# Flamingo block on one core: feed-forward rows transposed by DMA from f16 parts, phase loops written out

**Profile.** How to read it: one execution, slowest core, us unless ns; L and a number is a source line. 1 busy time by engine, 2 the same in 40 slices (tenths; PEclk the granted TensorE clock), 3 DMA queues, 4 the chain that set the end, 5 groups by cost and what they waited for, 6 DMA issues and landing times. The chain is left out here.

```text
span 453.5 us, 8142 instructions
## 1 busy us (share of the span) xinstructions
PE 400.8 (88%) x2374; PEld 213.4 (47%) x2374; DVE 298.8 (66%) x706; ACT 231.8 (51%) x421; POOL 96.2 (21%) x96
## 2 busy tenths in 40 slices
PE   1798508999989999989999989998999999999993
PEld 1455302354543553443544534435566566566553
DVE  5678502877856858747768567615969779778661
ACT  2183205666554566546655655765734444443440
POOL 8429380332060060150230400001011011001000
PEclk9998956999998999999999999999999999999999
DMA  7386039412031030030120210000001101101111
GB/s 202 75 193 154 23 96 328 149 58 68 22 100 31 0 117 13 22 119 0 36 85 20 78 53 3 0 1 0 3 1 46 46 0 46 46 0 46 48 46 49
DMA packets 31239, 27.48 MB, mean 61 GB/s; under 512 B 5936, under 2 KB 30688, under 8 KB 31216
## 3 DMA queue, kind: packets, MB, share of 16 engines
q1 hardware_dynamic: 31072, 27.08, 20.0%
q0 software_dynamic: 144, 0.12, 0.2%
HBM read 16.32 MB, written 9.02 MB: 56 GB/s over the span
## 5 line engine op out<-in xcount | busy, mean ns | idle before, releaser
L606 ACT ACTIVATE probs<-st_bank 103x512 f32<-103x512 f32 (+1 forms) x192 | 105.4, 595 | 64.9 <-PE st_bank L925 64.1
L785 DVE TENSOR_REDUCE neg_max<-mx_bank 128x2 f32<-128x308 f32 x256 | 105.0, 470 | 48.5 <-PE mx_bank L910 48.2
L925 PE MATMUL st_bank<-q_stack,k_stack 128*103 128x512 f16 (+1 forms) x192 | 71.6, 401 | 17.1 <-DMA q_stack<-neg_max_t 14.9
L910 PE MATMUL mx_bank<-k_stack,q_stack 126*128 (+1 forms) x256 | 69.5, 306 | 8.6 <-DMA q_stack<-q_scratch 6.5
L939 PE MATMUL pv_bank<-probs,v_cur 128*32 128x512 f32 x512 | 69.7, 617 | 0.3 <-ACT probs L606 0.3
L132 POOL TENSOR_TENSOR var_eps<-mean_var,eps 128x4 f32<-128x4 f32 x16 | 3.2, 201 | 285.6 <-DVE mean_var L151 285.6
L1435 ACT ACTIVATE n_silu<-n_gate_bank 128x512 f32<-128x512 f32 x48 | 28.6, 597 | 58.5 <-PE n_gate_bank L1526 58.4
L910 PEld LDWEIGHTS mx_bank<-k_stack,q_stack 126*128 126x128 f16 x256 | 21.7, 99 | 66.1 <-DVE neg_max L785 40.9
L1486 DVE SCALAR_TENSOR_TENSOR n_hidden<-n_up_bank,n_silu 128x512 f32<-128x512 f32 x48 | 32.8, 684 | 26.4 <-PE n_up_bank L1526 26.2
L925 PEld LDWEIGHTS st_bank<-q_stack,k_stack 128*103 (+3 forms) x192 | 24.0, 129 | 43.0 <-DMA q_stack<-neg_max_t 15.3
L1540 PE MATMUL n_down_bank<-w_d,n_h_hi 128*128 128x256 f16 x192 | 42.9, 273 | 0.9 <-DVE n_h_lo L1466 0.9
(11 more groups left out here) (123 smaller groups left out, 543.4 us busy)
## 6 DMA issues: line engine op xcount, KB each, us to landing
q_stack<-q_scratch SPq DMA_DIRECT2D x48, 128.0 KB, 2.6
out_dram<-x_sb SPq DMA_DIRECT2D x7, 512.0 KB, 2.9
x_sb<-in_x_dram SPq DMA_DIRECT2D x1, 2560.0 KB, 10.2
q_scratch<-q_hi SPq DMA_DIRECT2D x16, 128.0 KB, 3.8
q_scratch<-q_lo SPq DMA_DIRECT2D x16, 128.0 KB, 2.5
v_cur<-v_all SPq DMA_DIRECT2D x16, 103.0 KB
x_sb<-in_x_dram SPq DMA_DIRECT2D x3, 512.0 KB, 5.7
ctx<-in_ctx_t_dram SPq DMA_DIRECT2D x4, 308.0 KB, 5.1
```

What stands on the lines that cost most here:

```text
L606: act.activation(probs[0:n, i % (2 * ST_PER_GROUP), :], st_bank[i % 2][0:n, :], ACT.Exp, scale=EXP_SCALE).then_inc(exp_done, 1)
L785: dve.tensor_reduce(neg_max[:, t, 2 * p:2 * p + 2], mx_bank[m % 3][:, 0:PAIR_KEYS].rearrange("q (r k) -> q r k", r=2), AX.X, ALU.max, nega ...
L910: pe.matmul(mx_bank[m % 3][:, 0:PAIR_KEYS], q_stack[0:MAX_ROW, parity, p, P * t:P * t + P], k_stack[0:MAX_ROW, p // HALF_PAIRS, b, p % HAL ...
L925: pe.matmul(st_bank[i % 2][0:m, :], k_stack[:, p // HALF_PAIRS, b, p % HALF_PAIRS, ROWS * tile:ROWS * tile + m], q_stack[:, parity, p, :], ...
```

**Starting point.**

| what | before |
|---|---|
| device time, three runs | 454.60 / 456.33 / 456.36 us |
| profiled execution: span | 453.5 us |
| TensorE busy over the span | 400.8 us (88%) |
| VectorE / ScalarE busy | 298.8 / 231.8 us |
| feed-forward phase, first matmul to end of span | 313.7 to 453.5 us |
| f32 transposes in it (n_xt_bank, L1516) | 56, 7.5 us busy |
| read-outs xt_hi (L1421) / xt_lo (L1461) | 14 at 594 ns / 14 at 684 ns |

**Computes.**

```python
x = x + jnp.tanh(g_xattn[0]) * _L0_xattn_ref(_layernorm(x, axis=-1), ctx_1024, mask_BxS2_bk0, ...)
x = x + jnp.tanh(g_ffn[0]) * _L0_ffn_ref(_layernorm(x, axis=-1), w_gate, w_up, w_down)

def _L0_ffn_ref(x, w_gate, w_up, w_down):      # weights int32, times 1/127
    gate = jnp.einsum('bsd,hd->bsh', x, wg)    # d = 256, h = 768
    up = jnp.einsum('bsd,hd->bsh', x, wu)
    h = jax.nn.silu(gate) * up
    return jnp.einsum('bsh,dh->bsd', h, wd)
```

**Patch.** VectorE still writes the normalised rows `xh` in f32. ScalarE now turns the whole `xh` of a chunk into `xs_hi` (f16, 128x1024) and VectorE the remainder into `xs_lo`. SyncE issues eight DMA transposes per chunk, four of `xs_hi` and then four of `xs_lo`, each from 128x256 f16 into `xt_hi` or `xt_lo`. TensorE loses its transposes and starts a chunk when the eight DMAs have landed. The two PSUM banks `xt_bank` are gone. All engines' chunk loops of this phase are written out instead of a loop over pairs of chunks. Stores of finished rows stand behind the transposes in SyncE's order.

```diff
@@ -1336,6 +1336,8 @@
         return sem("n_" + name, st)
 
     waiter = f_sb("waiter", [P, 1])
+    xs_hi = f_sb("xs_hi", [P, TILES, DIM], F16)
+    xs_lo = f_sb("xs_lo", [P, TILES, DIM], F16)
     silu = f_sb("silu", [P, 2, CHUNK])
     hidden = f_sb("hidden", [P, 2, CHUNK])
     h_hi = f_sb("h_hi", [P, 2, HT, CHUNK], F16)
...
@@ -1345,7 +1347,6 @@
     def bank(name):
         return st.enter_context(nc.psum_tensor("n_" + name, [P, 512], F32))
 
-    xt_bank = [bank(f"xt_bank{i}") for i in range(2)]
     gate_bank = [bank(f"gate_bank{i}") for i in range(2)]
     up_bank = [bank(f"up_bank{i}") for i in range(2)]
     down_bank = [bank(f"down_bank{i}") for i in range(2)]
...
@@ -1376,21 +1378,31 @@
         return 3 if first(c) else 2
 
     def loop(engine, chunk):
-
-        chunk(0, 0)
-        with engine.Fori(0, (CHUNKS - 2) // 2) as i:
-            for j in range(2):
-                chunk(2 * i + 1 + j, 1 - j)
-        chunk(CHUNKS - 1, (CHUNKS - 1) % 2)
+        for c in range(CHUNKS):
+            chunk(c, c % 2)
 
     with nc.Block() as block:
 
         @block.sync
         def _(sp):
-            with sp.Fori(0, CHUNKS - 1) as c:
-                sp.wait_ge(y_done, 2 * c + (2 + Y_CREDIT))
-                rows = bass.ds(TILES * c, TILES)
-                sp.dma_start(out_rows[:, rows, :], x_sb[:, rows, :]).then_inc(stored, 16)
+            def turn_x(n, parity):
+
+                if not (isinstance(n, int) and n < 2):
+                    sp.wait_ge(up_psum, HT * (n - 1))
+                for xs, done, xt, turned in ((xs_hi, xs_hi_done, xt_hi, xt_hi_turned),
+                                             (xs_lo, xs_lo_done, xt_lo, xt_lo_turned)):
+                    sp.wait_ge(done, n)
+                    for i in range(TILES):
+                        sp.dma_start_transpose(xt[:, parity, :, P * i:P * i + P], xs[:, i, :]).then_inc(turned, 16)
+
+            def chunk(c, parity):
+                if not (isinstance(c, int) and c == CHUNKS - 1):
+                    turn_x(c + 1, 1 - parity)
+                if not first(c):
+                    sp.wait_ge(y_done, 2 * c + Y_CREDIT)
+                    rows = bass.ds(TILES * (c - 1), TILES)
+                    sp.dma_start(out_rows[:, rows, :], x_sb[:, rows, :]).then_inc(stored, 16)
+            loop(sp, chunk)
 
             for u in range(2):
                 sp.wait_ge(y_done, 2 * (CHUNKS - 1) + u + 1 + Y_CREDIT)
...
@@ -1402,23 +1414,19 @@
         def _(pool):
 
             pool.sem_inc(pool_step, 2)
-            with pool.Fori(0, CHUNKS - 1) as c:
+            for c in range(CHUNKS - 1):
                 inverse_deviation(pool, c + 1, stats_done, pool_step, var_eps, mean_var, eps, minus_half, rstd)
 
         @block.scalar
         def _(act):
 
-            act.sem_inc(xt_hi_done, DT)
-
             act.mul(out_gate[:], ffn_gate[:], WEIGHT_SCALE / HIDDEN_SCALE).then_inc(gate_ready, 1)
 
-            def x_high(n, parity):
-                for t in range(DT):
-                    act.wait_ge(xt_psum, DT * n + t + 1)
-                    if not (isinstance(n, int) and n < 2) and t == 0:
-
-                        act.wait_ge(up_psum, HT * (n - 1))
-                    act.activation(xt_hi[:, parity, t, :], xt_bank[t][:, :], ACT.Copy, scale=X_SCALE).then_inc(xt_hi_done, 1)
+            def x_high(n):
+                act.wait_ge(normed, n + 1)
+                if not first(n - 1):
+                    act.wait_ge(xt_hi_turned, 16 * TILES * (n - 1))
+                act.activation(xs_hi[:], xh[:], ACT.Copy, scale=X_SCALE).then_inc(xs_hi_done, 1)
 
             def high(c, parity, h):
                 act.wait_ge(hidden_done, HT * c + h + 1)
...
@@ -1437,7 +1445,7 @@
                     if h >= 1:
                         high(c, parity, h - 1)
                     if h == turn(c) and not (isinstance(c, int) and c == CHUNKS - 1):
-                        x_high(c + 1, 1 - parity)
+                        x_high(c + 1)
                 high(c, parity, HT - 1)
             loop(act, chunk)
 
...
@@ -1447,19 +1455,24 @@
 
             for done in (stats_step, stats_done, normed):
                 dve.sem_inc(done, 1)
-            dve.sem_inc(xt_lo_done, DT)
-
             def chunk_stats(n):
                 row_stats(dve, n, x_sb, stats, mean_var, stats_step, stats_done, normed, waiter)
 
             def chunk_norm(n):
-                normalise_rows(dve, n, x_sb, xh, mean_var, rstd, pool_step, xt_psum, normed)
-
-            def x_low(n, parity):
-                for t in range(DT):
-                    dve.wait_ge(xt_hi_done, DT * n + t + 1)
-                    dve.scalar_tensor_tensor(xt_lo[:, parity, t, :], xt_bank[t][:, :], X_SCALE, xt_hi[:, parity, t, :],
-                                             ALU.mult, ALU.subtract).then_inc(xt_lo_done, 1)
+                dve.wait_ge(pool_step, 2 * n + 2)
+                if not first(n - 1):
+                    dve.wait_ge(xs_lo_done, n - 1)
+                for t in range(TILES):
+                    last = dve.tensor_scalar(xh[:, t, :], x_sb[:, TILES * n + t, :], mean_var[:, t, 0:1],
+                                             rstd[:, t:t + 1], ALU.subtract, ALU.mult)
+                last.then_inc(normed, 1)
+
+            def x_low(n):
+                dve.wait_ge(xs_hi_done, n)
+                if not first(n - 1):
+                    dve.wait_ge(xt_lo_turned, 16 * TILES * (n - 1))
+                dve.scalar_tensor_tensor(xs_lo[:], xh[:], X_SCALE, xs_hi[:],
+                                         ALU.mult, ALU.subtract).then_inc(xs_lo_done, 1)
 
             def low(c, parity, h):
                 dve.wait_ge(h_hi_done, HT * c + h + 1)
...
@@ -1496,7 +1509,7 @@
                     if h in (start, start + 1) and not first(c):
                         residual(c - 1, h - start)
                     if h == turn(c) and not last_chunk:
-                        x_low(c + 1, 1 - parity)
+                        x_low(c + 1)
                 low(c, parity, HT - 1)
                 if last_chunk:
                     for u in range(2):
...
@@ -1505,17 +1518,6 @@
 
         @block.tensor
         def _(pe):
-            def x_transposes(n):
-                if not first(n):
-                    pe.wait_ge(normed, n + 1)
-                for t in range(DT):
-                    if not first(n):
-
-                        pe.wait_ge(xt_lo_done, DT * n)
-                    for i in range(TILES):
-                        last = pe.transpose(xt_bank[t][:, P * i:P * i + P], xh[:, i, P * t:P * t + P], ident[:])
-                    last.then_inc(xt_psum, 1)
-
             def gate_up(c, parity, h):
                 if not (first(c) and h < 2):
 
...
@@ -1543,16 +1545,13 @@
                 last.then_inc(down_psum, 1)
 
 
-            pe.sem_inc(xt_psum, DT)
-
             def chunk(c, parity):
                 last_chunk = isinstance(c, int) and c == CHUNKS - 1
-                pe.wait_ge(xt_hi_done, DT * c + DT)
-                pe.wait_ge(xt_lo_done, DT * c + DT)
+                if not first(c):
+                    pe.wait_ge(xt_hi_turned, 16 * TILES * c)
+                    pe.wait_ge(xt_lo_turned, 16 * TILES * c)
                 for h in range(HT):
                     gate_up(c, parity, h)
-                    if h == turn(c) and not last_chunk:
-                        x_transposes(c + 1)
                     if h in (1, 2) and not first(c):
                         down(c - 1, 1 - parity, h - 1)
                 if last_chunk:
```

More of the change, by code:

```diff
@@ L1357, in feed_forward_narrow @@
     normed = f_sem("normed")
-    xt_psum = f_sem("xt_psum")
-    xt_hi_done = f_sem("xt_hi_done")
-    xt_lo_done = f_sem("xt_lo_done")
+    xs_hi_done = f_sem("xs_hi_done")
+    xs_lo_done = f_sem("xs_lo_done")
+    xt_hi_turned = f_sem("xt_hi_turned")
+    xt_lo_turned = f_sem("xt_lo_turned")
     gate_psum = f_sem("gate_psum")
```

**Effect.** Slower: a run takes 11.1% more time than it did.

The changed kernel took 506.70 us (median of four runs, 505.99 to 507.01) against 456.35 us before (454.60 to 456.57): 1.111 times as long, 95% interval 1.108 to 1.114. The profiled execution spans 502.9 us against 453.5.

A forecast was written before the change was run, and what follows sets the result against it. The prediction took TensorE to bound the feed-forward phase: 456.3 - 6.5 (f32 transposes removed) + 8.4 (stalls in six chunks) + 6.0 (first chunk) = 464.2 us, given as 464 us, range 452 to 484.

The forecast's parts named there:

- What the change removes: In the feed-forward phase TensorE loses its f32 transposes, 0.93 us per chunk, seven times: 6.5 us less.
- Where the new path runs: In a middle chunk ScalarE has `xs_hi` at 367.3, `xs_lo` follows about 1.3 us later, SyncE issues eight transposes.
- The queue's time per transpose: On SyncE's queue each transpose takes 0.65 us, against 0.42 for a plain copy; six chunks stall 8.4 us in sum.
- What was priced at nothing: Straight loops, the feed-forward chunk loops written out on all engines, were taken to add no time.
- The named way to the other side: A transpose costs SyncE's queue no more than a plain copy; middle chunks don't stall, the first costs 4.2 us: 454.0 us.

**Why the prediction was wrong.**

The direction was right and the size was not: 464 us were forecast with a range of 452 to 484, and 506.7 were measured. The main cause of the measured outcome is the time that each DMA transpose holds SyncE's queue, 1.25 us, eight times per chunk; 10.2 us of issue and the landing of the last do not fit into the 6.4 us between the high part's readiness (367.0) and the chunk's earliest start (373.35). TensorE waits 40.4 us for them in seven chunks and runs at half clock behind each wait, which costs 16.1 us more; the f32 transposes taken off it give back 6.9. With the same bytes in two transposing DMAs per chunk instead of eight the kernel took 452.6 us.

**What the change removes.** The prediction took 0.93 us per chunk for the f32 transposes, seven times, 6.5 us. This was right, a little low: with two large transposes per chunk, where no middle chunk waits, middle chunks took 15.60 us against 16.61, 1.01 us less, and the first 0.9 us less, 6.9 us in all.

**Where the new path runs.** The prediction had ScalarE make the high part by 367.3, VectorE's low part follow in time, SyncE issue the eight in order, TensorE wait for the last. This was right within 0.4 us: the high part was there at 366.95, the low part waited for the queue and not the queue for it.

**The queue's time per transpose: the step that failed.** It was put at 0.65 us, one and a half times the 0.42 us of a plain 128 KB copy in the attention phase. It measured 1.25 us. A plain DMA of exactly this shape takes 0.65 us, so even the base was too low; transposing nearly doubles it. The range ended at 1.0 us per transpose, below the truth. The prediction also let the landing begin when the eighth issue had ended; the trace has the last transpose start at 376.0 and land at 378.4, 2.4 us from its start, so seven intervals and not eight stand ahead of it. This slip made the forecast larger, not smaller: at its own price of 0.65 us the sum with seven would have been 459.7 us. With the measured 1.25 us between issues and 2.4 us from the last issue to landing, the sum so corrected gives 7 x 1.25 + 2.4 = 11.2 us from the high part on: 367.3 + 11.2 - 373.7 = 4.8 us in each of six chunks, 322.2 + 11.2 - 324.0 = 9.4 us in chunk 1, and 456.3 - 6.5 + 28.8 + 9.4 = 488.0 us. The trace has waits of 5.1 to 5.2 us in a middle chunk and 9.7 us in chunk 1, 40.4 us where this sum has 38.2, so this term is now sized within 2.2 us.

The Trainium skill, page "DMA: Bandwidth & Descriptors", section "Why a DMA increments its semaphore by 16 and not by 1", gives 631 sequencer cycles for a small DMA transpose out of HBM against 512 for a plain DMA, a ratio of 1.23. Here, from SBUF to SBUF, the ratio was 1.25 / 0.65 = 1.9; the measurement decides.

**A term that was missing: the clock behind each wait.** The prediction priced each stall at its length only. Behind a wait of 5 us the granted clock is 0.50, and the first two steps of a chunk take up to 6.34 us instead of 3.45. The loss varies: 1.3 to 2.9 us in the six middle chunks, and 1.7 us in chunk 1, though its wait was the longest; 16.1 us in all. In the feed-forward phase this gives 139.8 - 6.9 + 40.4 + 16.1 = 189.4 us, against 190.0 measured; the corrected sum of the prediction comes to 488.0 + 2.2 + 16.1 = 506.3 us. With matmuls of no use put into the waits the clock stayed at full, the first two steps took 3.45 us in all seven chunks, and the kernel took 492.7 us. Of the 14.0 us that it gained, 11.8 lie inside the profiled span: the 16.1 us of the clock, less 4.6 us by which some transposes came later. The Trainium skill, page "TensorE: Matmul & The Clock Gate", section "Part 1: The HAM clock gate (the "warmup" mystery)", says that the clock goes to half when the engine idles, and the trace agrees: 0.50 behind the wait of 4.93 us.

**What was priced at nothing.** The prediction put the straight loops at nothing, and that was right: the kernel before with only its loops written out took 454.77 us, a ratio of 0.998.

**The named way to the other side.** The prediction's strongest way to a time that is not slower asked that a transpose cost the queue no more than a plain copy, and gave 454.0 us. Plain copies in the same places took 459.7 us: at 0.65 us each, and not 0.42, they still left 0.4 us of wait in each middle chunk and 4.8 us in chunk 1, with 2.2 us of slow matmuls behind it. But the same bytes in two transposing DMAs per chunk instead of eight took 452.6 us in one run, below the kernel before: the idea of moving the transposes off TensorE was sound, and cutting them into 64 KB pieces is what lost 54 us against that kernel.

What stays open: why a plain DMA of this shape holds the queue 0.65 us and one of attention's 128 KB copies 0.42; no run here varied its shape. Open too: what held up single transposes in the kernel with the added matmuls, and why the device time is 4 us longer than the span in the changed kernel and 1.6 us in the kernel before.

**What to carry to other kernels.**

Price a DMA transpose by the instruction, then ask how many stand one behind the other on a single queue between the data's readiness and its use; one transpose of 128x1024 cost the queue as much here as one of 128x256, so merge them into few large ones where the layout lets you, even if the consumer then has to read with a stride (larger than 128x1024 was not measured). Count a stall of several microseconds on TensorE as its own length and, on top, what the lower clock costs behind it; here that was 16.1 us on 40.4 us of waits, between a quarter and over a half of a wait of 5 us. A wait that the profile files under "issue" can still be for a DMA: compare the end of the queue's work plus the landing time with the first matmul.

**What the runs showed of the hardware.**

- A DMA transpose from SBUF to SBUF held SyncE's queue 1.25 us (1.17 to 1.39) whether it moved 64 or 256 KB; landing, from the start of the issue, was 2.4 and 3.2 us.
- A plain DMA of the same 64 KB tile held it 0.65 us from one issue to the next and landed after 2.0 us; a plain 128 KB copy in attention held it 0.42 us.
- TensorE reads its moving operand in four pieces of 128 columns, 256 columns apart, at the same pace as 512 in a row: 0.43 us from one pair of matmuls to the next in both.
- After 4.9 us without a matmul the granted clock was 0.50 for 5.75 us of matmuls; behind the six waits of about 5 us in that kernel the loss was 1.3 to 2.9 us, behind the one of 9.7 us it was 1.7 us. After the 2.8 us wait in the kernel with two large transposes the pairs behind it came every 0.43 us, so no clock was lost there.
